# Three GpSimd additions of each tile wait for a scan of their own step

### Which function is being tuned?

```python
def _ffn(x, gw, uw, dw):
    return jax.nn.silu(x @ gw.T) * (x @ uw.T) @ dw.T
# _L0_ffn_ref: one shared expert plus the top 2 of 8, F = 352
...
def _layer(x, g, b, W_in, b_in, W_h, b_h, W_out, b_out):      # _L0_attn_ref: two of these, one after the other
    x_n = (x - mu) * jax.lax.rsqrt(var + EPS) * g + b
    uv = jnp.einsum('btd,ed->bte', x_n, W_in) + b_in
    def step(h, uv_t):
        u_t, v_t = uv_t
        gate = jax.nn.sigmoid(u_t)
        cand = jnp.tanh(v_t + h @ W_h.T + b_h)
        h_new = gate * cand + (1.0 - gate) * h
        y = h_new @ W_out.T + b_out
        return (h_new, y)
    _, ys = jax.lax.scan(step, h0, (u, v))                    # 1024 steps, one behind the other
    return x + jnp.transpose(ys, (1, 0, 2))
...
x = x + 0.5 * _L0_ffn_ref(_layernorm(x), ...)
x = x + _L0_attn_ref(_layernorm(x), ...)
x = x + 0.5 * _L0_ffn_ref(_layernorm(x), ...)
```

### What does the change do?

Before each of the three additions GpSimd also waits until the first layer's scan of the step in which the addition is listed has ended. `h_ready[0]` counts the first layer's scans, `rnn_slot` gives the step of a half step, and where no step of the first layer runs nothing is waited for. The additions themselves, their order and all other engines' programs stay as they are.

```diff
+            def behind_scan(win, k):
+                g = rnn_slot(win, k - k % 2)
+                if g is not None and g < T:
+                    pool.wait_ge(h_ready[0], h_count(g, 0) + 1)
...
                     pool.wait_ge(in1.sem["act"], in1.past(win, "act", "y", d))
+                    behind_scan(win, at["biased"])
                     pool.tensor_tensor(y0b[win.parity(d)][:], y0[:], bo[:, 0, :], ALU.add).then_inc(in1.sem["pool"], 1)
                 if k == at["saved"]:
                     pool.wait_ge(in2[-1].sem["pool"], in2[-1].past(win, "pool", "biased", d - 2))
+                    behind_scan(win, at["saved"])
                     pool.tensor_tensor(x1[win.parity(d)][:], acc_a[win.parity(d)][:], bo[:, 1, :], ALU.add)\
...
                     pool.wait_ge(join.sem["dve"], join.past(win, "dve", "x", d - 2))
+                    behind_scan(win, k + d * HALVES)
                     pool.tensor_tensor(y1b[win.parity(d)][:], y1[:], x1[win.parity(d)][:], ALU.add).then_inc(stg.sem["pool"], 1)
```

### Where does the old version spend its time?

How to read it: one execution, slowest core, us unless ns; L and a number is a source line. 1 busy time by engine, 2 the same in 40 slices (tenths; PEclk the granted TensorE clock), 3 DMA queues, 4 the chain that set the end, 5 groups by cost and what they waited for, 6 DMA issues and landing times.

```text
span 933.9 us, 35091 instructions
## 1 busy us (share of the span) xinstructions
PE 884.8 (95%) x11640; PEld 733.3 (79%) x11640; DVE 788.4 (84%) x4914; ACT 537.7 (58%) x2919; POOL 267.0 (29%) x678
## 2 busy tenths in 40 slices
PE   4789999999999999999999999999999999799998
PEld 4667887878888787878788887878787888688687
DVE  4677888898998989998999989999989998788655
ACT  4434656566666666565666666665656665455433
POOL 4323124142323233241423232332414231220201
PEclk9899999999999999999999999999999999689899
DMA  8100000000000000000000000000000000000000
GB/s 220 39 4 2 5 2 5 3 3 3 8 3 8 3 8 4 2 8 2 9 2 8 2 9 2 8 2 3 8 3 8 3 5 3 5 2 3 7 2 7
DMA packets 12581, 10.14 MB, mean 11 GB/s; under 512 B 2064, under 2 KB 11632, under 8 KB 12400
## 3 DMA queue, kind: packets, MB, share of 16 engines
q1 hardware_dynamic: 12400, 7.89, 3.0%
HBM read 6.84 MB, written 1.05 MB: 8 GB/s over the span
## 4 chain that ended last, share of the span: by engine, by line
PE 81%; DVE 9%; issue 5%; ACT 3%; POOL 1%; DMA 0%; DVEq 0%; SPq 0%; ACTq 0%
PE gu L1203 31%; PE dn L1227 22%; PE zb L1249 22%; DVE hist L1070 6%; ACT feed L849 2%; DVE feed L1101 1%; PE zb L1150 1%; PE zb L1129 1%; PE zb L1123 1%; DVE hidden L1021 1%; PE zb L1132 1%; PE zb L1165 1%; ACT silu L855 0%; PE zb L1160 0%; POOL rt_exps_a L681 0%
## 5 line engine op out<-in xcount | busy, mean ns | idle before, releaser
L849 ACT ACTIVATE feed<-zb 128x4 f32<-128x4 f32 x2048 | 286.6, 178 | 323.2 <-PE zb L1249 299.3
L1203 PE MATMUL gu<-xs,w_hi 128*128 128x256 f16 (+3 forms) x2052 | 419.5, 270 | 6.0 <-DVE w_lo L1012 4.0
L1070 DVE TENSOR_TENSOR_SCAN hist<-coef,feed 128x24 f16<-128x24 f32 x2048 | 327.7, 198 | 70.7 <-ACT feed L849 36.8
L1249 PEld LDWEIGHTS zb<-hist,wh_hi 128*128 128x128 f16 x4096 | 256.3, 96 | 153.7 <-DVE hist L1070 103.8
L1249 PE MATMUL zb<-hist,wh_hi 128*128 128x2 f16 x4096 | 342.4, 170 | 27.0 <-DVE hist L1070 19.5
L1227 PE MATMUL dn<-wd,hidden 128*128 128x128 f32 x1890 | 352.0, 287 | 0.2
L1203 PE MATMUL gu<-xs,w_lo 128*128 128x256 f16 (+3 forms) x1026 | 274.4, 270 | 0.0
L1249 PE MATMUL zb<-hist,wh_lo 128*128 128x2 f16 x2048 | 273.5, 164 | 0.0
L1227 PEld LDWEIGHTS dn<-wd,hidden 128*128 128x128 f32 x1890 | 268.8, 191 | 3.2 <-DVE hidden L1021 0.6
L1021 DVE SCALAR_TENSOR_TENSOR hidden<-gu,silu 128x128 f32<-128x128 f32 (+1 forms) x864 | 238.2, 276 | 20.1 <-ACT silu L855 14.3
L1101 DVE TENSOR_TENSOR feed<-hist 128x16 f32<-128x16 f16 (+1 forms) x1067 | 188.6, 177 | 31.9 <-issue 1.7
(11 more groups left out here) (130 smaller groups left out, 654.1 us busy)
## 6 DMA issues: line engine op xcount, KB each, us to landing
w<-expert_gate SPq DMA_DIRECT2D x3, 352.0 KB, 6.1
w<-expert_up SPq DMA_DIRECT2D x3, 352.0 KB, 7.4
x<-x SPq DMA_DIRECT2D x32, 32.0 KB, 2.1
wd<-expert_down SPq DMA_DIRECT2D x4, 256.0 KB, 6.5
out<-acc_b SPq DMA_DIRECT2D x32, 32.0 KB, 1.8
wd<-expert_down SPq DMA_DIRECT2D x2, 192.0 KB, 8.1
w<-expert_gate SPq DMA_DIRECT2D x2, 176.0 KB, 6.1
w<-expert_up SPq DMA_DIRECT2D x2, 176.0 KB, 6.7
```

Source lines behind the costliest of these rows:

```text
L849: act.activation(c_slots, z.unsqueeze(2).to_broadcast([P, SEQS, 2]), ACT.Tanh, scale=1.0 / Z_SCALE).then_inc(c_ready[l], 1)
L1070: dve.tensor_tensor_scan(out=hist[:, place(g, l):place(g, l) + STATE], data0=at_step(coef[l][d % 2], t), data1=feed[g % 2][:, l].rearrange ...
L1203: mm = pe.matmul(dst, part[g][:, r], src[:, low, c], start=(g == 0 and p == 0), stop=(p == last), skip_group_check=True)
L1249: mm = pe.matmul(z, wh16[w][:, l, :], hist[:, place(g - 1, l) + slot:place(g - 1, l) + STATE:SLOTS], start=False, stop=(n == 2), skip_grou ...
```

### How fast was the old version?

| what | value |
| --- | --- |
| median of the runs | 936.97 us |
| the profiled execution | 935.67 us, span 933.9 us, mean granted clock 0.98 |
| PE, PEld busy | 884.8, 733.3 us |
| DVE busy | 788.4 us |
| ACT busy | 537.7 us |
| POOL busy | 267.0 us |
| chain that ended last, by engine | PE 81%, DVE 9%, issue 5%, ACT 3%, POOL 1% |
| PEld waiting for the scan (L1249 for L1070) | 103.8 us, 347 times |
| the three additions: y0b L720, x1 L723, y1b L734 | 9.1, 7.2, 7.9 us, 16 of each; means 569, 449, 494 ns |
| all 2048 scans (L1070) | 143 / 195 / 1261 ns, shortest, median, longest |
| start to start of two pairs of scans with no addition near (506.24 and 506.99) | 0.75 us |

### What did the forecast say?

TensorE was taken to bound the kernel, working 884.8 of 933.9 us but idling behind VectorE's scans. Per tile 0.21 - 0.06 + 0.30 - 0.02 - 0.15 = 0.28 us, times 16 about 4.5 us, gave 932.5 us, between 929.3 and 936.0.

### What happened to the run time?

New time over old: 1.0029, so close to no change.

The changed kernel took 939.51 us (median of 11 runs, 938.83 to 940.47), the kernel before 936.84 us beside it (11 runs): 2.67 us longer, ratio 1.0029 with a 95% interval of 1.0019 to 1.0038. The forecast was 932.5 us.

A forecast was written before the change was run, and what follows sets the result against it.

The forecast's parts named there:

- scans were held, and the change frees them: Pairs of scans under y0b's and x1's additions wait for the addition's end: 0.21 and 0.30 us lost in each tile.
- `feed` would be held instead: Behind the scans, the small addition feed becomes the held work: 0.06 us lost for y0b, 0.02 for x1, 0.15 for y1b.
- y0b: scans freed less `feed` held: In y0b's step, 0.21 us a tile comes back from the scans and 0.06 is lost at feed.
- x1: the same: In x1's step, 0.30 us a tile comes back from the scans and 0.02 is lost at feed.
- y1b: `feed` held, nothing freed: y1b's addition holds no pair today; moved from 511.22 to about 511.40, it makes feed and VectorE's step 0.15 us later.
- way to the slower side: Each moved addition holds feed and the following pair 0.2 us or more: 940 us; slower by over 0.2% had chance 0.06.
- when the addition starts: On GpSimd, a moved addition starts an estimated 0.1 us behind the first scan and takes 0.45 us.
- what is behind `feed`: On VectorE, feed ends about when the next pair can start anyway, 0.44 us after the last pair.
- What the waits cost: On GpSimd the waits themselves cost nothing, as nobody needs the three sums within the next step.

### Why was the prediction wrong?

**The main cause.** The moved addition of y1b holds VectorE where it held next to nothing before. In these rows GpSimd's addition of two SBUF tiles and VectorE's small addition `feed` (both inputs in SBUF) do not run beside each other: `feed` started 0.04 us behind y1b's addition and took 0.46 us for 0.22, ending 0.05 us after it. The statistics of y and the next pair of scans (one scan for each of the two layers) stand behind `feed` in VectorE's order, TensorE waits for the scans (0.48 us for 0.25), and the step takes 1.22 us for 0.99 in each of the 11 middle tiles (3 to 13 of 0 to 15). With this one wait alone the kernel took 941.41 us against 936.93; with all three 939.51 against 936.84. 16 times 0.23 us is 3.7 us, and the gain at x1 (0.09 us a tile) takes part of it back.

**Right: scans were held, and the change frees them.** The forecast read from the timeline that a pair of scans under y0b's or x1's addition ends one scan after the addition. After the change both pairs took 0.31 us for 0.52 and 0.61. That holding was real time: with the additions cut to 8 of 128 columns the steps shrank by 0.21 and 0.24 us and the kernel took 931.80 us. The Trainium skill says of this in "SBUF — State Buffer", "Who interferes with whom", that a VectorE instruction with two SBUF inputs contends with a GpSimd instruction that reads SBUF. By the same page of the Trainium skill, "SBUF: two separate sides", the one that starts first has the shared ports for its whole length. For the three additions the trace agrees: with the addition first, `feed` ends 0.03 to 0.05 us behind it, and a pair of scans one scan behind it. It does not agree for every GpSimd instruction: under GpSimd's power operation of 1.69 us, which reads two SBUF tiles of 8 columns, scans and `feed` took their usual time. In the other direction it agrees in kind only. VectorE's `xs` operation (two SBUF inputs) begins together with y0b's addition, and the addition takes 0.59 us; behind the scan, where no such operation stands at its start, it takes 0.46. The addition is longer by 0.14 us, half of what `xs` takes:

```profile
505.05 0.28 DVE L986 SCALAR_TENSOR_TENSOR xs<-fT_b,xs 128x128 f16<-128x128 f32 x1
505.05 0.59 POOL L720 TENSOR_TENSOR y0b<-y,bo 128x128 f32<-128x128 f32 x1 [2.21 <-ACT y L787]
```

Operations with one input from PSUM, `hidden` and `acc_b`, took 0.29 and 0.27 us under the addition, about as elsewhere (0.28 us in the mean and 0.26).

**Right in kind: `feed` would be held instead.** The forecast named it, for all three additions. Its sizes were wrong, and with them the sign of the sum:

| term, us a tile | forecast | measured |
| --- | --- | --- |
| y0b: scans freed less `feed` held | +0.15 | 0.00 |
| x1: the same | +0.28 | +0.09 |
| y1b: `feed` held, nothing freed | -0.15 | -0.23 |
| sum | +0.28 | -0.13 (terms not rounded) |

With what the short additions freed (0.21 and 0.24 us), holding `feed` cost 0.21 us at y0b, 0.15 at x1 and 0.23 at y1b, where the forecast had 0.06, 0.02 and 0.15. The forecast's way to the slower side, 0.2 us or more lost at each addition and 940 us, had about the right size for `feed`; only at y1b, where no scan was held before, was the loss larger than the gain.

**The step that failed: when the addition starts.** The forecast let it start an estimated 0.1 us behind the first scan of the pair, which is 0.26 us behind the pair's start for y0b and x1 with its 0.16 us for a scan, and 0.28 for y1b. Measured are 0.36 us for y0b and x1 and 0.38 for y1b. Two things make up the 0.1 us. The two scans of a pair overlap, so the first ends 0.21 us behind the pair's start and not at half of its 0.31 us; and from its end to the addition pass 0.15 us (y0b, x1) and 0.17 (y1b), in each of the middle tiles. The estimate had no row behind it, though it entered all three terms. There was one in the trace of before, with GpSimd waiting for the same kind of event: y1b's addition started 0.13 us behind the end of the VectorE instruction that released it.

```profile
510.80 0.29 DVE L949 SCALAR_TENSOR_TENSOR y<-zb,y0b 64x128 f32<-64x128 f32 x1
...
511.22 0.50 POOL L734 TENSOR_TENSOR y1b<-y,x 128x128 f32<-128x128 f32 x1 [0.86 <-DVE y L949]
```

With the addition 0.1 us later its end is 0.1 us later, and with it the end of `feed`, which starts under it in all three steps. At y1b this is the whole miss: `feed` ended 0.25 us later than before and not 0.15.

**The second miss: what is behind `feed`.** The forecast took the end of `feed` for the moment at which the next scans can start. They start 0.11 us later for y0b (508.33 to 508.44) and also 0.11 for x1 (517.90 to 518.01, with a maximum of 8 columns in between). A quiet step, one with no addition near (0.75 us from pair to pair), has room for that, a step with a late `feed` has not. For x1 the sum is: the pair ends at 517.37 and the next starts at 518.01, 0.64 us later, where a quiet step has 0.44; of the 0.30 us freed 0.20 are gone, which leaves about the 0.09 that the step gained. With short additions too the step of x1 gave only 0.24 of the 0.30 us. The forecast's 0.06 us for y0b and 0.02 for x1 do not follow from its own numbers either: by 0.26 for the start, 0.45 for the addition and 0.03 for the end of `feed`, `feed` would end 0.74 us behind the pair's start in both steps, before the next pair was due.

**What the waits cost.** As forecast, nothing that shows: with short additions the kernel took 931.80 us with them and 932.38 without, and the wait of x1 alone made the kernel faster (935.93 against 936.93).

**The clock.** The profiled execution of the changed kernel has TensorE at 1.2 instead of 2.4 GHz for 45.9 us, that of before for 39.0, all of it before 62 us and after 800 us from the start. It explains no part of the loss in the middle tiles, where the clock is full in both and the step of y1b is 0.23 us longer. The traces differ by 4.5 us and the medians by 2.67. The last two windows (the last tile and the 44 steps behind it) are 1.6 us longer in the trace of after, but they are 0.6 to 2.1 us longer in the traces of all the other kernels too, among them three that are faster as a whole. So this part is not put to the change, whose 16 times 0.13 us, 2.1 us, lie within the measured difference's interval of 1.8 to 3.6 us.

### What carries over to other kernels?

Moving a GpSimd operation out of the way of one VectorE operation can put it in the way of the next one with two SBUF inputs; before moving it, list all that VectorE does in the length of the operation from its new start, and what stands in order behind each. Take that new start from a row in which GpSimd waits for the same kind of event, not from an estimate, when the gap is as long as the terms of the sum, and do not take half of a pair for one operation: look whether the two overlap. Where one edit moves several operations, price each by itself: here one gained 0.09 us a tile, one nothing, and one lost 0.23, and the one that lost had held no scan to begin with. When two traces are laid over each other, lay a third and a fourth over them as well: the 0.03 us a tile outside the three steps turned out to belong to the one trace of before and not to the change.

### What did the runs show of the hardware that was not expected?

From the end of a scan to the start of a GpSimd addition that waits for it pass 0.15 to 0.17 us in the three places. A GpSimd addition over 128 columns took 0.45 to 0.46 us where no two-input operation of VectorE was running at its start, and one over 8 columns 0.20 us, so a short operation is far from proportionally shorter. `feed` ended 0.04 us behind the short one too, but that cost it only 0.02 us at y1b (0.20 for 0.18).

How long a GpSimd instruction runs does not say whether it holds VectorE: additions of 0.45 us held scans and `feed`, and power operations of 1.69 us, which also read two SBUF tiles, held neither (87 scans and 56 `feed` additions within them, none over 0.21 us). Nor is it always the later one that is held. In y1b's step of the kernel before, the second scan of the pair started 0.02 us behind the addition's start and took its usual 0.18 us, and the addition took 0.50 us for 0.45. Why these two cases differ from a scan under y0b's or x1's addition no run here shows.
